# Expert norms in 32-column tiles, expert outputs with stationary weights, last sublayer's input masked by spreading

### What does this kernel compute?

```python
# third sublayer: each token takes 2 of 16 experts (hidden width 64), in order of expert number
def _lmlp(x, W1, b1, W3, b3, W2, b2):
    a = jax.nn.silu(_llinear(x, W1, b1)[..., 1:])
    s = a * _llinear(x, W3, b3)[..., 1:]
    h = jnp.concatenate([_time(s), s], axis=-1)     # _time: sqrt(sum(s * s) + 1)
    return _llinear(h, W2, b2)
...
# sixth sublayer
expert_idx = jnp.argmax(logits, axis=-1)
h = jnp.einsum('th,ehi->tei', x, W1) + b1
h = jax.nn.gelu(h, approximate=False)
onehot = jax.nn.one_hot(expert_idx, E, dtype=x.dtype)
intermediate = jnp.einsum('te,tei->ti', onehot, h)
y = intermediate @ Wo + bo + x
```

### Which lines change?

1. Norms: an indicator of 32 columns is stationary and the squares move, 128 columns at a time, into four row groups of 32 of one PSUM region; ACT copies the 128 by 128 result and PE transposes it. Two steps are added, one on ACT and one on PE.
2. Outputs: the weights are stationary and both kept halves move together as 256 columns, so there are 8 matmuls in place of 16; ACT copies the 128 by 256 result and PE transposes it in two pieces.
3. Last sublayer: PE spreads the transposed mask over 128 rows by four bf16 matmuls, and DVE multiplies the spread mask by the transposed input. POOL's masked copies, four float32 transposes and one ACT copy of 512 columns go.
4. The wide keys are copied out of PSUM by ACT and no longer by DVE.
5. The ORDER strings of all four engines are written anew (not shown).

```diff
-CONST16 = [("ident", 128), ("ones", 128), ("pick", 8), ("bias_q", T), ("causal_q", T), ("bias_k0", 16 * T), ("bias_k1", 16 * T),
+CONST16 = [("ident", 128), ("ones", 128), ("pick", 8), ("sel4", NF * 128), ("bias_q", T), ("causal_q", T), ("bias_k0", 16 * T), ("bias_k1", 16 * T),
            ("sel", 16 * 128)]
-CONST32 = [("ident", 128), ("head", 4), ("iota", NE), ("iota_up", NE), ("origin", D), ("pair", 2), ("ones", 2)]
+CONST32 = [("ident", 128), ("head", 4), ("iota", NE), ("iota_up", NE), ("origin", D), ("pair", 96)]
...
-        squares = part_of(big, 0, 1024)
+        squares, sumsT = part_of(big, 0, 1024), part_of(big, 1024, 128)
+        outsT = part_of(big, 1152, 2 * D)
...
-                def masked():
-                    pool.wait_ge(ev["fchosen"][s], nth(n, "fchosen"))
-                    pool.tensor_tensor(fmask[s].rearrange("p (e d) -> p e d", e=NF),
-                                       xn[s][:, :].unsqueeze(1).to_broadcast([128, NF, D]),
-                                       sm[s][:, 19:23].unsqueeze(2).to_broadcast([128, NF, D]), ALU.mult)\
-                        .then_inc(ev["fmasked"][s], 1)
-
...
+                def sums_out():
+                    act.wait_ge(ev["sums"][s], nth(n, "sums"))
+                    act.activation(sumsT[s], b[s][0][:, 0:128], ACT.Copy).then_inc(ev["sumsT"][s], 1)
+
+                def outputs_out():
+                    act.wait_ge(ev["outs"][s], nth(n, "outs"))
+                    act.activation(outsT[s], b[s][1][:, 0:2 * D], ACT.Copy).then_inc(ev["outsT"][s], 1)
+
...
+                def wide_k_out():
+                    act.wait_ge(ev["lkv"][s], nth(n, "lkv", 0))
+                    act.activation(wk[s].rearrange("p (i c) -> p i c", i=2),
+                                   banks[s][:, :].rearrange("p (i c) -> p i c", i=2)[:, :, 0:4 * C], ACT.Copy)\
+                        .then_inc(ev["lks"][s], 1)
+
...
                 def masked_out():
                     act.wait_ge(ev["fflip"][s], nth(n, "fflip"))
-                    act.activation(fT[s], b[s][0], ACT.Copy)
-                    act.activation(mT[s][:, :], b[s][1][:, 256:320].bitcast(BF16), ACT.Copy).then_inc(ev["fT"][s], 1)
+                    act.activation(mT[s][:, :], b[s][1][:, 256:320].bitcast(BF16), ACT.Copy).then_inc(ev["fmT"][s], 1)
 
...
                 def norms():
                     dve.wait_ge(ev["norms"][s], nth(n, "norms"))
                     for j in range(2):
-                        dve.tensor_tensor_reduce(out=junk[s][:, NE * j + 32:NE * j + 32 + NE], in0=b[s][0][:, 0:NE],
-                                                 in1=mk[s][:, NE * j:NE * j + NE], scale=1.0, scalar=0.0,
+                        dve.tensor_tensor_reduce(out=junk[s][:, NE * j + 32:NE * j + 32 + NE].rearrange("p (j m) -> p j m", j=4),
+                                                 in0=b[s][0][:, 0:128].rearrange("p (j x) -> p j x", j=4)[:, :, 0:4],
+                                                 in1=mk[s][:, NE * j:NE * j + NE].rearrange("p (j m) -> p j m", j=4),
+                                                 scale=1.0, scalar=0.0,
                                                  op0=ALU.mult, op1=ALU.add, accum_out=sm[s][:, j:j + 1])
-                    dve.tensor_copy(sm[s][:, 2:3], b[s][0][:, NE:NE + 1]).then_inc(ev["time_in"][s], 1)
+                    dve.tensor_copy(sm[s][:, 2:3], b[s][0][:, 4:5]).then_inc(ev["time_in"][s], 1)
 
...
-                    link(dve.tensor_tensor(oe[s][:, 0:2 * D], b[s][1][:, 0:2 * D], tw[s], ALU.add))
+                    link(dve.tensor_tensor(oe[s][:, 0:2 * D], b[s][1][:, 2 * D:4 * D], tw[s], ALU.add))
...
-                def wide_k():
-
-                    dve.wait_ge(ev["lkv"][s], nth(n, "lkv", 0))
-                    dve.tensor_copy(wk[s].rearrange("p (i c) -> p i c", i=2),
-                                    banks[s][:, :].rearrange("p (i c) -> p i c", i=2)[:, :, 0:4 * C])\
-                        .then_inc(ev["lks"][s], 1)
-
...
+                def mask_x():
+                    dve.wait_ge(ev["fspread"][s], nth(n, "fspread"))
+                    dve.tensor_tensor(fT[s].rearrange("p (e t) -> p e t", e=NF), b[s][0].rearrange("p (e t) -> p e t", e=NF),
+                                      xT[s][:, :].unsqueeze(1).to_broadcast([128, NF, T]), ALU.mult).then_inc(ev["fT"][s], 1)
+
...
-                    for c in range(8):
-                        pe.matmul(b[s][0][:, 2 * c:2 * c + 2], squares[s][:, 128 * c:128 * c + 128], k32("pair"),
-                                  start=True, stop=True)
-                    pe.matmul(b[s][0][:, 16:18], sh[s][:, 256:384], k32("ones"), start=True, stop=True)\
-                        .then_inc(ev["norms"][s], 1)
+                    for u in range(2):
+                        for j in range(4):
+                            pe.matmul(b[s][0][32 * j:32 * j + 32, 0:128], k32("pair")[:, 32 * u:32 * u + 32],
+                                      squares[s][:, 128 * (2 * j + u):128 * (2 * j + u) + 128],
+                                      start=(u == 0), stop=(u == 1 and j > 0))
+                    pe.matmul(b[s][0][0:32, 0:128], k32("pair")[:, 64:96], sh[s][:, 256:384], start=False, stop=True)\
+                        .then_inc(ev["sums"][s], 1)
+
+                def flip_sums():
+                    pe.wait_ge(ev["sumsT"][s], nth(n, "sumsT"))
+                    pe.transpose(b[s][0][:, 0:128], sumsT[s], ident).then_inc(ev["norms"][s], 1)
 
                 def outputs(j):
-                    to = b[s][1][:, D * j:D * j + D]
-                    for c in range(8):
-                        pe.matmul(to, kept[s][:, 1024 * j + 128 * c:1024 * j + 128 * c + 128],
-                                  w(2, "w2")[:, 128 * c:128 * c + 128], start=(c == 0), stop=False)
-                    last = pe.matmul(to, mT[s][:, :], row("e" + "AB"[j]), start=False, stop=True)
+                    if j == 0:
+                        pe.wait_ge(ev["kept"][s], nth(n, "kept", 1))
+                    to = b[s][1][:, 0:2 * D]
+                    chunks = kept[s].rearrange("p (j c t) -> p j c t", j=2, c=8)
+                    for c in range(4 * j, 4 * j + 4):
+                        pe.matmul(to.rearrange("p (j t) -> p j t", j=2), w(2, "w2")[:, 128 * c:128 * c + 128], chunks[:, :, c, :],
+                                  start=(c == 0), stop=False)
                     if j == 1:
-                        last.then_inc(ev["experts"][s], 1)
+                        for i in range(2):
+                            last = pe.matmul(to[:, D * i:D * i + D], row("e" + "AB"[i]), mT[s][:, :], start=False, stop=(i == 1))
+                        last.then_inc(ev["outs"][s], 1)
+
+                def flip_outputs():
+                    pe.wait_ge(ev["outsT"][s], nth(n, "outsT"))
+                    for i in range(2):
+                        last = pe.transpose(b[s][1][:, 256 + D * i:256 + D * i + D], outsT[s][:, D * i:D * i + D], ident)
+                    last.then_inc(ev["experts"][s], 1)
 
...
-                def flip_masked():
-                    pe.wait_ge(ev["fmasked"][s], nth(n, "fmasked"))
+                def flip_chosen():
+                    pe.wait_ge(ev["fchosen"][s], nth(n, "fchosen"))
+                    pe.transpose(b[s][1][:, 256:320].bitcast(BF16), mk[s][:, :], k16("ident")).then_inc(ev["fflip"][s], 1)
+
+                def spread_chosen():
+                    pe.wait_ge(ev["fmT"][s], nth(n, "fmT"))
                     for e in range(NF):
-                        pe.transpose(b[s][0][:, T * e:T * e + T], fmask[s][:, D * e:D * e + D], ident)
-                    pe.transpose(b[s][1][:, 256:320].bitcast(BF16), mk[s][:, :], k16("ident")).then_inc(ev["fflip"][s], 1)
+                        last = pe.matmul(b[s][0][:, T * e:T * e + T], k16("sel4")[:, 128 * e:128 * e + 128], mT[s][:, :],
+                                         start=True, stop=True)
+                    last.then_inc(ev["fspread"][s], 1)
 
...
+    c16[0:NF, ccol["sel4"]] = np.repeat(np.eye(NF), 128, axis=1)
...
-    c32[:, fcol["pair"]] = p[:, None] // EI == np.arange(2)[None, :]
-    c32[:, fcol["ones"]] = 1.0
+    pair = np.zeros((128, 3, 32), np.float32)
+    for u in range(2):
+        pair[p, u, 2 * u + p // EI] = 1.0
+    pair[:, 2, 4] = 1.0
```

More of the change, by code:

```diff
@@ L63 @@
 SIGNALS = {
-    "pool": ["xn0", "xn1", "xn2", "time", "otime", "rescale", "rescale", "rescale", "xn3", "xn4", "xn5", "xn6", "fmasked",
+    "pool": ["xn0", "xn1", "xn2", "time", "otime", "rescale", "rescale", "rescale", "xn3", "xn4", "xn5", "xn6",
              "xn7", "out_ready"],
@@ L67 @@
             "v1", "xT1", *attention(1, "q", "probs", "oraw", "probs", "oraw", "oT"), "mlp_act",
-            "xT2", "logits", "gexp", "shared_silu", "silu", "silu", "maskT", "square", "time_part", "lvs",
+            "xT2", "logits", "gexp", "shared_silu", "silu", "silu", "maskT", "square", "sumsT", "outsT", "time_part", "lks", "lvs",
```

(75 more changed lines are left out.)

### What does the profiler show before the change?

One profiled execution on the slowest core, in us unless ns is written; L12 is line 12 of the kernel. 1 busy time (PEld: TensorE's weight loads), 2 busy tenths in 40 slices (PEclk: granted clock), 3 DMA queues, 4 the chain that ended last, 5 costly groups with the idle time before them and its releaser, 6 DMA issues.

```text
span 989.8 us, 21578 instructions
## 1 busy us (share of the span) xinstructions
PE 935.7 (95%) x8912; PEld 765.5 (77%) x8912; DVE 696.1 (70%) x1992; ACT 408.3 (41%) x838; POOL 302.6 (31%) x580
## 2 busy tenths in 40 slices
PE   5989899999999998999999999999999999999996
PEld 3659885899766996589966699669986589957996
DVE  6896978664687788666468778877547868787642
ACT  2448314433345723333334581344324465144331
POOL 4202262204611146021452114611262221541026
PEclk9999989999999999799999999999999999899999
DMA  5500000000000000000000000000000000000000
GB/s 171 224 2 2 1 2 7 2 1 1 12 9 4 2 2 8 1 2 1 3 10 10 3 2 2 9 1 2 1 6 8 1 1 2 2 1 2 1 2 11
DMA packets 7858, 13.24 MB, mean 13 GB/s; under 512 B 2288, under 2 KB 6512, under 8 KB 7280
## 3 DMA queue, kind: packets, MB, share of 16 engines
q1 hardware_dynamic: 7760, 11.86, 3.6%
HBM read 10.81 MB, written 1.05 MB: 12 GB/s over the span
## 4 chain that ended last, share of the span: by engine, by line
PE 75%; DVE 12%; POOL 6%; ACT 4%; issue 2%; DMA 1%; SPq 0%; POOLq 0%; DVEq 0%; ACTq 0%
PE banks L834 11%; PE banks L817 8%; PE banks L948 6%; PE banks L909 5%; PE banks L843 4%; PE banks L993 4%; PE banks L878 4%; DVE big L574 4%; DVE top L573 4%; PE banks L1026 3%; PE banks L957 3%; PE banks L983 3%; PE banks L971 3%; ACT big L391 3%; PE banks L940 3%; PE banks L964 2%
## 5 line engine op out<-in xcount | busy, mean ns | idle before, releaser
L573 DVE TENSOR_REDUCE top<-banks 128x8 f32<-128x960 f32 (+1 forms) x128 | 152.0, 1187 | 52.7 <-PE banks L824 36.4
L391 ACT ACTIVATE big<-banks 120x1024 f32<-120x1024 f32 (+1 forms) x128 | 130.0, 1024 | 112.3 <-PE banks L834 111.8
L313 POOL TENSOR_TENSOR rstd<-mean_var,powers 128x1 f32<-128x1 f32 x128 | 25.1, 196 | 486.8 <-DVE mean_var L548 486.6
L574 DVE TENSOR_TENSOR big<-banks,top 128x960 f32<-128x960 f32 (+1 forms) x128 | 152.5, 1191 | 4.4
L834 PE MATMUL banks<-const,big 128*120 128x128 f32 (+1 forms) x1024 | 137.1, 279 | 8.5 <-DVE big L574 7.6
L834 PEld LDWEIGHTS banks<-const,big 128*120 128x120 f32 (+1 forms) x1024 | 113.0, 141 | 28.2 <-DVE big L574 19.7
L817 PE MATMUL banks<-extra,q_heads 32*128 32x512 f32 (+1 forms) x384 | 104.9, 646 | 0.9 <-ACT v_ones L385 0.8
L314 POOL TENSOR_TENSOR rstd<-rstd,powers 128x1 f32<-128x1 f32 x128 | 72.1, 563 | 10.0
L909 PEld LDWEIGHTS banks<-xT,weights 128*128 128x128 f32 x512 | 67.2, 191 | 2.1
L948 PE MATMUL banks<-weights,big 128*128 128x128 f32 x512 | 68.7, 294 | 0.0
L843 PE MATMUL banks<-big,v_ones 128*32 128x128 f32 (+1 forms) x1536 | 60.6, 281 | 7.3 <-ACT big L391 6.6
(11 more groups left out here) (188 smaller groups left out, 1747.5 us busy)
## 6 DMA issues: line engine op xcount, KB each, us to landing
weights<-weights_dram SPq DMA_DIRECT2D x1, 2048.0 KB, 15.8
weights<-weights_dram SPq DMA_DIRECT2D x1, 1801.0 KB, 10.5
weights<-weights_dram SPq DMA_DIRECT2D x1, 1410.0 KB, 18.9
x_in<-x_dram SPq DMA_DIRECT2D x16, 64.0 KB, 1.8
const<-c_dram SPq DMA_DIRECT2D x2, 512.0 KB, 8.7
out_dram<-xl SPq DMA_DIRECT2D x16, 64.0 KB, 1.6
raw_rows<-rows_dram SPq DMA_DIRECT2D x3, 256.2 KB, 5.9
ctx_in<-ctx_dram SPq DMA_DIRECT2D x16, 45.5 KB
```

The lines of the kernel that those rows point to most:

```text
L391: act.activation(probs[s][0:keys, :], banks[s][0:keys, :], ACT.Exp, scale=scale)\
L573: link(dve.tensor_reduce(largest, sc, AX.X, ALU.max))
L574: dve.tensor_tensor(shifted[s][:, 0:8 * keys].rearrange("p (i j t) -> p i j t", i=2, j=4), sc, largest.unsqueeze(3).to_broadcast([128, 2, ...
```

### How long did it take before?

| what | value |
|---|---|
| median of 3 runs | 1002.23 us (998.66 to 1007.86) |
| the profiled execution, its own time | 991.63 us |
| its span | 989.8 us |
| granted TensorE clock, mean share of full speed | 0.983 |
| PE busy | 935.7 us (95%) |
| PE weight loads busy (they overlap PE) | 765.5 us (77%) |
| DVE busy | 696.1 us (70%) |
| ACT busy | 408.3 us (41%) |
| POOL busy | 302.6 us (31%) |
| chain of waits that ended last | PE 75%, DVE 12%, POOL 6%, ACT 4%, issue 2%, DMA 1% |

### Faster or slower?

Run time went down by 3.0%.

The changed kernel took 966.03 us (median of 4 runs, 965.84 to 966.75), against 1000.44 us for the kernel before (996.6 to 1007.86): a ratio of 0.9697, 95% interval 0.9659 to 0.9735.

The account below looks back on a forecast made before the run. PE, busy 95% of the span, was taken to bound the kernel. Norms 22, outputs 1 and last sublayer 5 us sum to 28 us less PE work; less a little for two round trips, this gave 976 us, between 958 and 998.

Parts of the forecast that it names:

- Step 1: Whole kernel: four slots interleave, so a shorter PE stage shortens the span nearly one for one; added steps elsewhere are hidden.
- Step 2: Norms: 36.2 us of PE becomes 11 us of matmuls, four at once, plus 2.5 us of transposes; saves about 22 us.
- Step 3: Outputs: 256 matmuls of 256 columns take 62.5 us, transposes 5 us, against 68.7 us; saves only about 1 us.
- Step 4: Last sublayer: four float32 transposes per item, 9.9 us in all, become 64 bf16 spreads, 4.8 us; saves 5 us.
- The rival that was named: Expert sublayer: two added hops per item leave PE waiting, 40 us exposed, about 1014 us; chance of slower 0.06.

### Why was the prediction right?

The prediction gave 976 us with a range of 958 to 998 by one argument: PE bounds the kernel, and the sum of PE work falls by 28 us. The measured time is 966 us, 34 us under the first runs of before and 30 us under the 22 runs of it beside the experiments (median 996.0). The direction and the bound were right; of the sum, all three terms were too large and one, the clock, was missing.

That 976 lies so near the measured time is in part luck. At a like clock PE's rows fall by 15.4 us for the norms and 3.7 for the last sublayer and grow by 1.7 for the outputs: 17.4 us and not 28. The clock, for which the prediction had no term, brought about as much again (an estimate, worked out below).

**The main cause is the norms, by their form on PE and by the clock that the old form cost.** Put into the kernel before and nothing else, the new norms took it from 996.9 to 980.76 us; put back alone in the changed kernel, the old norms took it from 966.03 to 986.93 us. So the norms are worth 16 to 21 of the 30 us.

Two more runs part the form from the clock. Widening the moving side of the old norm matmuls from 2 to 128 columns in the kernel before, which adds 2 us of PE work, took it from 995.8 to 988.58 us. The changed kernel with that same wide old form in place of the 32-column tiles took 984.25 us, and with the tiles it takes 966.03 us. On this path 7.2 us came from the clock alone (after paying 2 us of work), 18.2 from the tiles, and 4.3 from all the rest (outputs, masking, key copy and order of the steps), in which the mean clock rose from 0.985 to 0.994.

What the rest is worth depends on the path. Added to the kernel that already has the new norms, it took 980.76 to 966.03 us, 14.7 us; PE's busy time stayed there (913.2 and 914.5 us in the two traces), and its idle time fell from 64.1 to 49.6 us. The shares of the masking, the key copy and the order in this were not parted.

**Step 1, that PE time becomes time of the kernel nearly one for one: right.** At a clock of 0.994 to 0.996 on both sides, replacing the wide old norms by the tiles took 38.3 - 20.8 = 17.5 us off PE's rows and 18.2 us off the kernel.

**Step 2, the norms save 22 us because their matmuls run four at once: the mechanism was right, the size too large.** Eight of the nine matmuls do run four at once: 10.3 us / 256 = 40 ns an instruction, where 39 was forecast from the attention's form. The Trainium skill, TensorEngine Tiling (Array Packing), section Performance Considerations, advises this for a narrow moving side: swap the stationary and the moving operand and use column tiles; the trace agrees, with 40 ns in place of 30.4 us / 256 = 119 ns. But the ninth, the shared expert's, has no partner and takes 6.1 us / 32 = 191 ns, and the 16 lone transposes take 4.4 us / 16 = 275 ns and not the 155 ns of transposes that come four together. The norms took 20.8 us where 14 were forecast, so they save 15.4 and not 22.

**Step 3, the outputs save 1 us: they save none.** The price of 256 moving columns was right, 60.7 us / 256 = 237 ns against an interpolated 244. But the 68.7 us of the old form held stretches of low clock. In three other kernels, in which no fall hit them, the same old matmuls took 62.2 to 63.0 us. With their mask matmuls, which the prediction left out of the sum, that is 70.0 us against 71.7 for the new form and its transposes (6.6 us), so at equal clock the transposes eat the gain. With the old outputs put back the changed kernel took 965.55 us, the same as with the new.

**Step 4, the last sublayer saves 5 us of PE: 3.7 by the rows.** Four spreads cost 6.2 us / 64 = 97 ns an instruction, not the 75 ns of a run of eight. This part was not run by itself, and neither was the key copy on ACT.

**The term that was missing is the clock.** In the 22 runs of the kernel before, the time followed the mean granted clock of the run closely: 991.4 us at 0.983, 996 at 0.977 to 0.978, 1005.2 at 0.967, about 8.3 us for each 0.01 (a straight line through them, correlation -0.98). Carried on to the 0.995 of the changed kernel, which is beyond those runs and so an estimate, the kernel before would take 982 us; some 14 of the 30 us are then clock and some 16 work.

Two sources of it are visible. Behind five of the 16 two-column steps in the trace of the kernel before, the clock fell although PE was busy without a gap, and with 128 columns in the same place it stayed at 1.00 behind all 16; that is shown by the run. All five, and the four such falls in the traces of the two other kernels with two-column norms, came where the key products of the fifth sublayer followed (in one case behind a pair of transposes); whether another order alone would avoid them was not tested.

A fall behind idle time at the turn to the next four items (0.50 to 0.58 from 395 to 410 us in the kernel before) is in the three traces with the old order (before, before with wide norms, before with the new norms), and not in the four of the new order that have the changed outputs or the changed norms; that the new order is what removes it was not tested by itself. The Trainium skill, TensorE: Matmul & The Clock Gate, section Why this matters for your kernels, warns of idle gaps between bursts of matmuls; the trace agrees there, behind a wait of 2.6 us, but the falls at 125 and 135 us came with PE busy for 5.00 of 5.00 us, which that advice doesn't cover. Falls behind short waits remain in the changed kernel too: 0.91 and 0.75 between 50 and 60 us.

**The rival that was named, new waits on the two added round trips, was real but did not win.** In the changed kernel PE's idle time is lower than before, 49.6 against 54.1 us. With the new norms alone in the old order it rose to 64.1 us and the kernel took 980.76 us, although PE's busy time, 913.2 us, was as low as the changed kernel's 914.5. In the new lists of steps the round trip of the norms is hidden: taking it out, with the old norms put back, leaves 48.0 us of idle time (narrow form) or 48.6 us (wide form) where the changed kernel has 49.6. But the new lists bring nothing by themselves: with the three old parts in the new lists the kernel took 994.25 us, and at the clocks that both showed, 0.980 and 0.983, two runs of it were 6 to 8 us slower than the kernel before. Part of that shows in a row that no edit touched: the attention matmuls with 480 moving columns take 29.9 us of PE in the kernel before and 34.4 in the changed one, though one of them lasts as long (611 and 613 ns), so they overlap less. The prediction had no term for this. The lists were made for the new steps and only adapted for that run, so this doesn't say that they are a bad order in general.

### What carries over to other kernels?

When a matmul has a moving side of a few columns and a full stationary block, turn it round, so that the small operand is stationary in 32-column tiles: four then run at once, and even with a transpose added behind them the norms took 20.8 us in place of 36.2. Price every piece in the form in which it will run: a lone tile or a lone transpose cost 191 and 275 ns here, where the packed or grouped ones cost 40 and 155. Before summing PE rows, read the granted clock over the stretches: rows of before that hold a low clock make the old form look dearer than it is (68.7 us against 62.2 to 63.0 here), and a clock below 1.00 is itself time to win. When a fall has no wait ahead of it, look at which two steps stand next to each other there.

### What did the runs show of the hardware that was not expected?

A PE that is busy without a gap can still lose its clock: behind five of the 16 steps of 18 matmul instructions with two moving columns each, 2.1 us long, the granted clock fell, to 0.66 over a 5 us stretch at three of them, while with 128 columns in the same place, 2.2 us long, it stayed at 1.00. All five came where the 16 instructions of the key products followed at once. The time of a run followed its clock: the runs of before spread over 991 to 1005 us, those of the kernel after over 965.8 to 966.8. And a matmul of two moving columns is hardly cheaper than one of 128 in float32, 119 against 32.1 us / 256 = 125 ns; the weight loads of the two-column ones were busy for 29.8 us, the matmuls for 30.4.
